# Output projection as three fp32r products with norm and gate tile by tile, and 125-row transfers in two parts

### What is the reference?

```python
x = x + gnn(layernorm(x))              # N = 1250 rows, 768 wide; two GATv2 layers over 20000 edges, a norm after each
x = x + ffn(layernorm(x))              # one sequence of 1250 rows

def ffn(x):
    x = x + attention(layer_norm(x, ln1_w, ln1_b))      # 12 heads of 64; ends in y @ proj_w + proj_b
    x = x + moe(layer_norm(x, ln2_w, ln2_b))            # 8 experts, top 2, 390 slots each
    return x

def moe(u):
    logits = u @ w_g                                    # (1250, 8)
    topk_idx = top_k(logits, 2)
    # rank of each row within its expert, rows over the capacity dropped, softmax over the two chosen
    xb = rows of u gathered by slot
    out = gelu(xb @ fc_w + fc_b) @ pj_w + pj_b
    return weighted sum of each row's two slots
```

### What was edited?

The diff does four things. A helper makes each transfer of 125 rows as one of 112 and one of 13 rows. Rows of biases and norm weights are spread to 128 partitions and 125 of them used. The output projection takes three products of fp32r parts (high and low halves of both operands) in place of one fp32 product. The stages of projection with norm and of routing become one: a tile of 125 rows is projected, normed, turned and multiplied with the gate while the next tiles are projected; wo comes in six pieces on two queues, and h and x come back two tiles at a time. The gate's six products go to four column groups of 32 of one PSUM bank, and a product with a folding matrix adds them. Ranking and scatter are as before.

```diff
+        def in_parts(eng, to, frm, landed):
+            for part in (slice(0, 112), slice(112, P)):
+                eng.dma_start(to[part], frm[part]).then_inc(landed, 16)
...
-                            sp.dma_start((hs_dram, hd_dram)[k][t * P:t * P + P, :], rowx[m % 2][:, :]
-                                         ).then_inc(stored[m % 2], 16)
+                            in_parts(sp, (hs_dram, hd_dram)[k][t * P:t * P + P, :], rowx[m % 2], stored[m % 2])
...
-                            sp.dma_start(acc[:, w:w + 2, :], rows(hd_dram)[:, w:w + 2, :]).then_inc(hd_in[w // 2], 16)
-                        for to, name in ((lnw, "ln_w"), (lnb, "ln_b")):
-                            sp.dma_start(to[:, :], spread(a[f"L0_gnn_{name}"][bass.ds(l, 1)].rearrange("a d -> (a d)"), P)
-                                         ).then_inc(ln_in, 16)
+                            in_parts(sp, acc[:, w:w + 2, :], rows(hd_dram)[:, w:w + 2, :], hd_in[w // 2])
...
-                    sp.dma_start(x[:, :, :], rows(a["x"])).then_inc(x_in, 16)
+                    sp.dma_start(onw_all[:, :], spread(a["L0_gnn_on_w"], 128)).then_inc(on_in, 16)
+                    sp.dma_start(onb_all[:, :], spread(a["L0_gnn_on_b"], 128)).then_inc(on_in, 16)
+                    in_parts(sp, x, rows(a["x"]), x_in)
...
-                    sp.dma_start(rows(x_dram), x[:, :, :]).then_inc(spilled, 16)
-                    sp.dma_start(rows(h_dram), h[:, :, :]).then_inc(spilled, 16)
+                    in_parts(sp, rows(x_dram), x, spilled)
+                    in_parts(sp, rows(h_dram), h, spilled)
...
-            with nc.Block() as block:
-                @block.sync
-                def _(sp):
-                    sp.dma_start(wo[:, :, :], a["L0_ffn_attn_proj_w"].rearrange("(c p) n -> p c n", p=128)
-                                 ).then_inc(wo_in, 16)
-                    sp.dma_start(h[:, :, :], rows(h_dram)).then_inc(back, 16)
-                    sp.dma_start(bo[:, :], spread(a["L0_ffn_attn_proj_b"], P)).then_inc(b_in, 16)
-                    sp.dma_start(x[:, :, :], rows(x_dram)).then_inc(back, 16)
-                    sp.dma_start(w2[:, :], spread(a["L0_ffn_ln2_w"], P)).then_inc(b_in, 16)
-                    sp.dma_start(b2[:, :], spread(a["L0_ffn_ln2_b"], P)).then_inc(b_in, 16)
-                @block.tensor
-                def _(pe):
-                    pe.wait_ge(wo_in, 16)
-                    for t in range(NT):
-                        if t >= 4:
-                            pe.wait_ge(v9, 3 * (t - 4) + 1)
-                        for k in range(2):
-                            for c in range(KC):
-                                ins = nc.tensor.matmul(bank[2 * (t % 4) + k][0:P, 0:384], oT[:, c, t * P:t * P + P],
-                                                       wo[:, c, 384 * k:384 * k + 384], start=(c == 0),
-                                                       stop=(c == KC - 1))
-                        ins.then_inc(done, 1)
-                @block.gpsimd
-                def _(pool):
-                    pool.wait_ge(b_in, 48)
-                    norm_pool(pool, o, temps, w2)
-                @block.scalar
-                def _(act):
-                    norm_act(act, h, o, temps)
-                @block.vector
-                def _(dve):
-                    ch = Chain(dve, v9)
-                    dve.wait_ge(b_in, 48)
-                    dve.wait_ge(back, 32)
-                    for t in range(NT):
-                        dve.wait_ge(done, t + 1)
-                        nc.vector.tensor_tensor(row[:, 0:384], bank[2 * (t % 4)][0:P, 0:384], bo[:, 0:384], ALU.add)
-                        ch.link(nc.vector.tensor_tensor(row[:, 384:D], bank[2 * (t % 4) + 1][0:P, 0:384],
-                                                        bo[:, 384:D], ALU.add))
-                        ch.link(nc.vector.tensor_tensor(h[:, t, :], h[:, t, :], row[:, :], ALU.add))
-                        ch.do(nc.vector.tensor_tensor(x[:, t, :], x[:, t, :], h[:, t, :], ALU.add))
-                    ch.wait()
-                    layer_norm(ch, h, o, temps, w=w2, b=b2)
...
+            wo_part = [sb("wo_high", [128, KC, D], F32R, ctx), at_place("wo_low", [128, KC, D], F32R, wo_at)]
+            oT_part = [sb("oT_high", [128, KC, N], F32R, ctx), at_place("oT_low", [128, KC, N], F32R, o_at)]
...
+            SPLIT_ORDER = [("o", 0), ("o", 1), ("w", 0), ("o", 2), ("w", 1), ("o", 3), ("w", 2), ("o", 4), ("w", 3),
+                           ("o", 5), ("w", 4), ("w", 5)]
+            def wo_load(eng, c):
+                eng.dma_start(wo[:, c, :], a["L0_ffn_attn_proj_w"][c * 128:c * 128 + 128, :]).then_inc(wo_in[c], 16)
             with nc.Block() as block:
                 @block.sync
                 def _(sp):
+                    for c in range(0, KC, 2):
+                        wo_load(sp, c)
+                    sp.dma_start(bo_all[:, :], spread(a["L0_ffn_attn_proj_b"], 128)).then_inc(bo_in, 16)
+                    for k in range(NT // 2):
+                        in_parts(sp, h[:, 2 * k:2 * k + 2, :], rows(h_dram)[:, 2 * k:2 * k + 2, :], h_back[k])
+                        if k == 0:
+                            sp.dma_start(w2_all[:, :], spread(a["L0_ffn_ln2_w"], 128)).then_inc(ln2_in, 16)
+                            sp.dma_start(b2_all[:, :], spread(a["L0_ffn_ln2_b"], 128)).then_inc(ln2_in, 16)
+                        in_parts(sp, x[:, 2 * k:2 * k + 2, :], rows(x_dram)[:, 2 * k:2 * k + 2, :], x_back[k])
                     sp.dma_start(wg[:, :, :], a["L0_ffn_w_g"].rearrange("(c p) e -> p c e", p=128)).then_inc(wg_in, 16)
...
-                                out=slot_in, in_=o[:, t, :], in_offset=None,
+                                out=slot_in, in_=u[:, t, :], in_offset=None,
...
-                    turn_pe(pe, o, bank, turned, taken)
-                    pe.wait_ge(taken, TURNS)
-                    pe.wait_ge(wg_in, 16)
-                    for t in range(NT):
+                    def project(t):
+                        if t >= 2:
+                            pe.wait_ge(added, 2 * (t - 2) + 2)
                         for c in range(KC):
-                            ins = nc.tensor.matmul(lg_p[0:P, t * NX:t * NX + NX], uT[:, c, t * P:t * P + P],
-                                                   wg[:, c, :], start=(c == 0), stop=(c == KC - 1))
-                    ins.then_inc(lg_done, 1)
+                            if t == 0:
+                                pe.wait_ge(o_low, c + 1)
+                                pe.wait_ge(w_low, c + 1)
+                            for q, (p_o, p_w) in enumerate(((0, 0), (0, 1), (1, 0))):
+                                for half in range(2):
+                                    ins = nc.tensor.matmul(made_p[t % 2][half][0:P, 0:384],
+                                                           oT_part[p_o][:, c, t * P:t * P + P],
+                                                           wo_part[p_w][:, c, 384 * half:384 * half + 384],
+                                                           start=(c == 0 and q == 0), stop=(c == KC - 1 and q == 2))
+                        ins.then_inc(done, 1)
+                    def turn(t):
+                        pe.wait_ge(normed, t + 1)
+                        if t >= 1:
+                            pe.wait_ge(uT_taken, t)
+                        for c in range(KC):
+                            ins = nc.tensor.transpose(turn_p[c // 3][:, c % 3 * P:c % 3 * P + P],
+                                                      u[:, t, c * 128:c * 128 + 128], ident[0:P, 0:P])
+                        ins.then_inc(u_turned, 1)
+                    def gate(t):
+                        pe.wait_ge(uT_taken, t + 1)
+                        if t == 0:
+                            pe.wait_ge(wg_in, 16)
+                            pe.wait_ge(part_clear, 1)
+                        else:
+                            pe.wait_ge(parts_taken, t)
+                        for c in range(KC):
+                            j = 32 * (c % 4)
+                            ins = nc.tensor.matmul(part_p[j:j + NX, 0:P], wg[:, c, :], uT[:, t % 2, c, :],
+                                                   start=(c < 4), stop=(c + 4 >= KC))
+                        ins.then_inc(gated, 1)
+                    def add_parts(t):
+                        pe.wait_ge(parts_taken, t + 1)
+                        if t == 0:
+                            pe.wait_ge(fold_ready, 1)
+                        nc.tensor.matmul(lg_p[0:P, t * NX:t * NX + NX], lgT[:, t % 2, :], fold[:, :], start=True,
+                                         stop=True).then_inc(folded, 1)
+                    for t in range(NT + 4):
+                        if t < NT:
+                            project(t)
+                        if 2 <= t < NT + 2:
+                            turn(t - 2)
+                        if 3 <= t < NT + 3:
+                            gate(t - 3)
+                        if t >= 4:
```

(202 more changed lines are left out.)

11 lines of the change are left out of this document (4 added, 7 removed).

### What did one profiled run look like?

The page is one execution under the profiler, slowest core; times in us unless marked ns, Lnnn a source line. Parts: engine busy times, 40 slices in busy tenths (PEclk is TensorE's granted clock), DMA queues, the critical chain, the costliest instruction groups (busy, mean ns, idle before and its releaser), DMA issues. The chain is left out here.

```text
span 4148.2 us, 62009 instructions
## 1 busy us (share of the span) xinstructions
PE 3314.4 (80%) x22393; PEld 2877.5 (69%) x22393; DVE 2140.9 (52%) x3153; ACT 1474.7 (36%) x3333; POOL 843.5 (20%) x837
## 2 busy tenths in 40 slices
PE   2949987957679959901999985549999999999992
PEld 2948874527668835500878763439999999999992
DVE  4435547885355558877344441424544444535543
ACT  2014436862044438932344430113223223232220
POOL 1024445731044437711000000120000000000002
PEclk9979998978889979955999997669999999999996
DMA  2147766842267758802102102063434334433323
GB/s 105 57 146 225 229 211 215 305 140 90 76 211 224 224 167 297 300 33 90 46 16 69 37 1 108 1 198 122 135 117 145 130 107 152 138 123 130 122 96 123
DMA packets 226755, 566.65 MB, mean 137 GB/s; under 512 B 25053, under 2 KB 125601, under 8 KB 226464
## 3 DMA queue, kind: packets, MB, share of 16 engines
q0 software_dynamic: 68800, 312.74, 23.4%
q1 hardware_dynamic: 156153, 245.40, 17.9%
q10 hardware_dynamic: 1511, 4.50, 0.3%
HBM read 507.22 MB, written 55.30 MB: 136 GB/s over the span
## 5 line engine op out<-in xcount | busy, mean ns | idle before, releaser
L773 POOL DMA_INDIRECT gs<-hs_dram,src_item x682 | 666.5, 977 | 571.6 <-PE gnn_ L1023 238.1
L1062 PE MATMUL gnn_<-gs,oh 128*125 128x388 f32 x1400 | 465.6, 495 | 8.9 <-ACT gs L1104 6.4
L838 DVE TENSOR_TENSOR gs<-gs,gnn_ 128x776 f32<-128x776 f32 x314 | 302.2, 963 | 257.1 <-PE gnn_ L991 257.0
L1081 ACT ACTIVATE rz<-gnn_ 128x384 f32<-128x384 f32 x664 | 290.6, 489 | 381.7 <-PE gnn_ L1004 380.5
L1103 ACT ACTIVATE gs<-gs,exT 128x96 f32<-128x96 f32 x1400 | 402.2, 362 | 48.8 <-DMA gs<-hs_dram,src_item 43.9
L1875 PE MATMUL ring_<-xT_high,wf_high 128*128 128x390 f32 x1152 | 397.1, 345 | 14.2 <-DVE xT_low L2008 11.2
L1062 PEld LDWEIGHTS gnn_<-gs,oh 128*125 128x125 f32 x1400 | 252.8, 189 | 221.2 <-DVE oh L919 63.7
L1875 PE MATMUL accu_<-hid_high,wj_high 128*128 128x390 f32 x1152 | 400.0, 347 | 0.0
L1875 PE MATMUL ring_<-xT_high,wf_low 128*128 128x390 f32 x1152 | 394.9, 343 | 0.0
L1875 PE MATMUL ring_<-xT_low,wf_high 128*128 128x390 f32 x1152 | 394.4, 342 | 0.0
L1875 PE MATMUL accu_<-hid_high,wj_low 128*128 128x390 f32 x1152 | 393.3, 341 | 0.0
(11 more groups left out here) (346 smaller groups left out, 6024.4 us busy)
## 6 DMA issues: line engine op xcount, KB each, us to landing
wf<-in_L_ffn_exp_fc_w_dram SPq DMA_DIRECT2D x96, 768.0 KB, 6.0
wj<-in_L_ffn_exp_proj_w_dram SPq DMA_DIRECT2D x96, 768.0 KB, 4.4
gs<-hs_dram,src_item POOLq DMA_INDIRECT x682, 4.6
drow<-drel_dram SPq DMA_DIRECT2D x78, 125.0 KB
slot_in<-zero SPq DMA_DIRECT2D x1, 9360.0 KB, 51.8
xs<-slot_in POOLq DMA_DIRECT2D x8, 1152.0 KB
slot_out<-ys POOLq DMA_DIRECT2D x8, 1152.0 KB, 5.1
hs_dram<-x SPq DMA_DIRECT2D x20, 378.9 KB
```

The lines of the kernel that those rows point to most:

```text
L773: nc.gpsimd.indirect_dma_start(out=gs[:, s, :], out_offset=None, in_=table, in_offset=bass.IndirectOffsetOnAxis(ap=at, axis=0)).then_inc(g ...
L838: nc.vector.tensor_tensor(to, to, ex_p[place_of[i] % 2][:, :, 0:W2], ALU.add).then_inc(z_ready, 1)
L1062: ins = nc.tensor.matmul(sums[r % SUMS][0:P, k, 0:W2], oh[:, o + u, :], gs[:, s + u, k * W2:k * W2 + W2], start=(u == 0), stop=(u == n - 1))
L1081: nc.scalar.activation(rz[:, i % 8, 384 * half:384 * half + 384], zt[n % 3][:, 0:384], ACT.Relu).then_inc(relu_done, 1)
```

### What were the times without the change?

| | before |
|---|---|
| median of three runs | 4150.36 us |
| profiled execution, its own time | 4149.73 us |
| its span on the profile | 4148.2 us |
| TensorE matmul busy | 3314.4 us (80%) |
| VectorE busy | 2140.9 us (52%) |
| ScalarE busy | 1474.7 us (36%) |
| GpSimd busy | 843.5 us (20%) |
| DRAM traffic over the span | 136 GB/s |

### What did the forecast say?

The prediction took slow 125-row transfers and VectorE's idle time for loads before projection and routing as the cost to remove. Savings of 83 + 28 + 14 + 7 = 132 us gave about 4018 us, range 3970 to 4065.

### What happened to the run time?

The kernel now needs 3.6% less time.

The changed kernel took 3996.65 us (3994.17 to 3998.05, median of 4 runs) against 4149.19 us for the kernel before on the same chip: ratio 0.9639, 95% interval 0.9624 to 0.9653, some 150 us less. The forecast was 4018 us.

What follows compares the result with a forecast made beforehand.

Steps and rivals of the forecast that it cites:

- The rate of the loads: Loads of wo and others, nearly all in 125 rows at about 130 GB/s, would in two parts move near 238 GB/s.
- The projection and routing: From VectorE's idle time for loads to the copy of the logits: 200 us become 117 us, 83 us less.
- The graph layers: Gathers held up to 40.7 us per layer for 3.84 MB of 125 rows: about 14 us less each, 28 us for both.
- The spill before attention: Spill to DRAM before attention holds ScalarE 16.7 us, of which some 14 us should go.
- The small loads and stores: Small weight loads and stores elsewhere in the kernel would give about 7 us.

### Why was the prediction right?

**The cause of the outcome.** The kernel fell from 4149.2 to 3996.7 us for two reasons of comparable weight. The transfers in two parts alone, 112 and 13 rows for each 125 and the weights spread to 128 partitions, gave 79 us (4064.1 against 4143.4 us); the joined stage alone, with all transfers in one part, gave 59 us (4084.4 against 4143.4 us). Transfers of 125 rows ran at a DMA share of 0.32 and 129 GB/s, as 112 and 13 rows at 1.03 and 244 GB/s; cut as 124 and 1 rows they ran at 0.26 and 102 GB/s, and the kernel took 4193 us. The packets in flight at a time were mostly 5, at least 16, and mostly 4. The traces do not name the engine of a packet; with one packet on an engine at a time these are 5, 16 and 4 engines. What counts is over how many engines the rows of one transfer are dealt, not that there are two transfers. The Trainium skill, "DMA: Bandwidth & Descriptors", in the section on why a DMA increments its semaphore by 16, says that a transfer runs on the largest number of engines, 16 at most, that divides the sizes of its slowest dimensions; the traces agree for 125 rows (5 of 16 is 0.31, measured 0.32) and for 124 (4 of 16 is 0.25, measured 0.26).

**The rate of the loads, put near 238 GB/s, measured 244.** The rate was taken over from a load of 128 rows, without a reason why 125 rows were slow. It held; the reason came only with the run of 124 and 1 rows.

**The projection and routing, forecast 83 us, measured 94.** It was said that the wait of 77.9 us for the loads goes, that the stage then is 17 us of splits, ten tiles of 9 us and a tail of 10 us, 117 us for 200. Measured were 105.7 us: 19.4 us to the first tile, nine steps of 8.2 us on average (5.8 at first, 7.9 later, one of 15.4), and 12.2 us from the last tile to the logits. The mechanism was right. Of the 16 us between 90 us of tiles and 74, 9 are a step too many in the sum, since the last tile lies in the tail, and 7 the size of a step. In a later step of 7.9 us VectorE, put at 8 to 9 us a tile, works 6.1 us and waits 1.8 us for TensorE. The step of 15.4 us was not foreseen: TensorE waited there for the gate's weights, 24 KB at the end of the queue, and with that load moved to the front the step took 7.7 us. That the products are fp32r was the smaller part of the gain: with plain fp32 products the same stage took 114.8 us, 9 us more.

**The graph layers, forecast 28 us, measured 28.** From the start of an edge stage to its first addition the two layers took 48.7 and 46.3 us before, 33.9 and 33.2 us after, as the wait of the gathers for the destination rows fell from 79.1 to 51.1 us in both layers together.

**The spill before attention, forecast 14 us, measured none.** This step failed. ScalarE's wait of 16.7 us for the transfers to DRAM was taken for time on the path. The wait went, and that norm and attention still took 569.5 us for 569.4. The timeline of ScalarE before shows why, with two windows of the same stretch (window, its us, then busy us of TensorE, its weight loads, VectorE, ScalarE, GpSimd, granted TensorE clock, DMA share, GB/s):

```profile
1982.79 0.61 ACT L1408 ACTIVATE h<-G_,bq 128x416 f32<-128x416 f32 x1 [16.74 <-DMA h_dram<-h]
1983.30 1.10 ACT L1408 ACTIVATE h<-S_,bq 128x418 f32<-128x418 f32 x2
1984.28 0.62 ACT L1408 ACTIVATE h<-S_,bcol 128x416 f32<-128x416 f32 x1
1987.59 0.61 ACT L1408 ACTIVATE h<-S_,bcol 128x418 f32<-128x418 f32 x1 [2.69 <-PE S_ L1296]
```

```profile
1970.00:1980.00 10.00, 10.00 (x49) 9.75 (x49) 0.00 (x0) 0.00 (x0) 0.00 (x0) 0.91 0.51 186
1980.00:1990.00 10.00, 10.00 (x54) 9.86 (x53) 0.00 (x0) 2.71 (x5) 0.00 (x0) 1.00 0.28 88
```

Four evacuations (copies out of TensorE's banks) follow the wait within 2.1 us, and then ScalarE waits for TensorE again, which had never stopped: its banks held out. The wait was slack. Only with 124 and 1 rows, when it grew to 59.3 us, did TensorE stand still for 31.7 us, and the end moved by 31 us; so some 28 us of such a wait cost nothing here (59.3 less 31.7).

**The small loads and stores, forecast 7 us, measured about 31.** This term was too small. From the first sum of rows to the end the kernel took 52.3 us before and 38.6 us after; the stores of the output no longer move in 125 rows beside the gathers (DMA share 0.63 before, 0.89 after). The two graph projections gave 8 us, the norms between the graph layers and attention 7.5 us, as VectorE's waits for their weights fell from 10.8 to 6.9 and from 19.9 to 16.3 us, and ranking and experts 2 us.

**The sum.** The forecast of 132 us came within 20 us of the measured 152 partly by luck: 14 us too much for the spill stand against 24 too little for the small transfers and 11 too little for the stage.

### What carries over to other kernels?

Read the DMA share of a stretch that holds only one kind of transfer: a third of the engines busy while an engine waits is a shape, not a bandwidth, and cutting the rows into a piece that deals out over all engines and a small rest nearly doubled the rate here (129 to 244 GB/s). Before a wait is priced, look whether the engine behind it catches up afterwards without the next one noticing; a wait followed by back-to-back work and then a wait for the producer is slack. When stages are joined, the smallest load that the in-order engine needs first should not stand last in the queue: here that cost 8 us of the stage in the trace, though the whole time did not show them.

### What was not expected of the hardware?

With 124 and 1 rows the spill before attention moved only 70 to 75 GB/s at a share of 0.25, while the loads of the joined stage moved 102 GB/s at 0.26. A packet of 3072 bytes took some 170 ns in those stores and 123 ns in those loads. No run explains the difference, and it is part of the 73 us by which that run missed its expectation of 4120 us. It is open, too, why a packet takes 207 ns with 16 in flight and 123 ns with 4 or 5, which holds the gain in rate below the gain in engines.

Between 2654 and 2689 us of the kernel before, TensorE turned rows and made the gate's products at a granted clock of 0.60 (0.5 is 1.2 GHz, 1.0 is 2.4 GHz) after having stood idle for 38 us during the norm; the 120 instructions of the gate's products were busy 23.3 us. In the joined stage, between the projection's products, the clock stayed at 1.00 from 2501 to 2530 us, and the 12 such instructions of a tile, now with the gate's weights as the held operand and in four column groups, took 0.60 us, 7.6 us for all 120 with the slower first ones. What of this is the clock and what the new form no run separates.
